# Pairing 64-row low products on the halves of TensorE's array, with other start rows, 40 warm-up turns and the u bias on VectorE

## What was changed

56 of the 64 `k` products and 36 of the 48 `v` products lose their last matmul, the one with `rl`. Two such products, in two banks, get it together in a new job (`kr`, `vr`): one takes the high context rows 0 to 63 on partitions 0 to 63, the other takes a copy of them, made by ScalarE, on partitions 64 to 127 (`CU`). Both banks are copied only after that job. The first norm's rows now come by a load that repeats them over 112 partitions; the `row` jobs, their copies and the tile of ones are gone. There are 40 identity turns in place of 30. The bias of u is added by VectorE (`ub`) from PSUM to SBUF ahead of tanh. All lists of jobs are ordered anew; only the beginning of one is shown.

```diff
-WARM_UPS = 30
+WARM_UPS = 40
+def apart(job):
+
+    kind, l = job[:2]
+    return kind == "v" and l > 0 or kind == "k" and (l > 0 or job[2] % HP >= 4)
...
 PE_WORDS = (
-    "row.0:0 v.0.1.4:1 va.0.0.0:0 v.0.0.0 row.1:2 v.0.0.4:3 v.0.0.3:4 turn.0.0:1 v.0.0.5:3 k.0.0:5 v.0.1.5:4 "
+    "va.0.0.0:0 v.0.0.0 v.0.0.2:1 v.0.0.3:2 v.0.0.4:1 turn.0.1:3 v.0.1.4:4 v.0.0.1:5 k.0.0:0 turn.0.0:6 v.0.1.5:7 "
...
+    def await_product(eng, job):
+
+        if apart(job):
+            job = (job[0] + "r",) + job[1:-1] + (job[-1] // 2,)
+        eng.wait_ge(ready[job[0]], PE_NTH[job])
...
-                    e = job[1]
-                    if e == 0:
-                        sp.dma_start(first_row, rows_in[0:1, :]).then_inc(row_in, 16)
-                    else:
-                        if e == 1:
-                            sp.wait_ge(ready["row"], PE_NTH["row", 1])
-                        load_rows(sp, e)
+                    load_rows(sp, job[1])
...
-                nc.tensor.matmul(o, rh, CT[:, b, 2, :], start=False, stop=False)
+                last = nc.tensor.matmul(o, rh, CT[:, b, 2, :], start=False, stop=False)
+                if not alone:
+                    return last
                 return nc.tensor.matmul(o, rl, CT[:, b, 2, :], start=False, stop=True)
...
+            def rest_half(b, a, tt):
+
+                return CU[64:128, b, tt] if a else CT[0:64, b, 2, tt]
...
-                if kind == "row":
-
-                    i = job[1]
-                    n = (2 * D, D)[i]
-                    pe.wait_ge(consts_set, 4)
-                    pe.wait_ge(row_in, 16)
-                    nc.tensor.matmul(o[0:T, 0:n], ones[:, :], first_row[:, 2 * D * i:2 * D * i + n], start=True, stop=True) \
-                        .then_inc(ready[kind], 1)
...
+                elif kind == "kr":
+
+                    _, l, i = job
+                    b = i // 4
+                    pe.wait_ge(ctx_copied, max(ACT_NTH["cu", x] for x in range(B)))
+                    for a in range(2):
+                        hp = 2 * i + a
+                        _, rl = wcols("ca_k", 1, hp % HP * 128, 128)
+                        last = nc.tensor.matmul(ps[:, bank_of(("k", l, hp)), 0:SP], rl[64 * a:64 * a + 64, :],
+                                                rest_half(b, a, slice(0, SP)), start=False, stop=True)
+                    last.then_inc(ready[kind], 1)
+                elif kind == "vr":
+
+                    _, l, b, t = job
+                    pe.wait_ge(ctx_copied, max(ACT_NTH["cu", x] for x in range(B)))
+                    for a in range(2):
+                        _, rl = wcols("ca_v", 1, a * HALF, HALF)
+                        last = nc.tensor.matmul(ps[0:KC, bank_of(("v", l, b, 2 * t + a)), :],
+                                                rest_half(b, a, slice(t * KC, (t + 1) * KC)), rl[64 * a:64 * a + 64, :],
+                                                start=False, stop=True)
+                    last.then_inc(ready[kind], 1)
...
-                    if which == "u":
-                        await_rows(pe, EVENTS)
-                        bias_rows(o[0:T, 0:D], BU)
...
+                elif kind == "cu":
+
+                    b = job[1]
+                    act.wait_ge(ctx_high, ACT_NTH["ctx", b, 1])
+                    copy(CU[64:128, b, :], CT[0:64, b, 2, :].bitcast(F32)).then_inc(ctx_copied, 1)
...
-                        act.wait_ge(ready["gi"], PE_NTH["gi", which, b])
-                        nc.scalar.activation(u2[:, b, :], o[0:T, 0:D], ACT.Tanh, scale=0.5).then_inc(freeing(job), 1)
+                        await_freed(act, ("gs", "u", b))
+                        nc.scalar.activation(u2[:, b, :], u2[:, b, :], ACT.Tanh, scale=0.5).then_inc(u_made, 1)
...
+                elif kind == "ub":
+
+                    b = job[1]
+                    dve.wait_ge(ready["gi"], PE_NTH["gi", "u", b])
+                    await_rows(dve, EVENTS)
+                    nc.vector.tensor_tensor(u2[:, b, :], o[0:T, 0:D], BU, ALU.add).then_inc(freeing(job), 1)
```

More of the change, by code:

```diff
@@ L71, in users @@
     if kind == "ca_v":
-        return [("v", l, b, n) for b in range(B) for n in range(i, 6, 2)]
+        return [("vr", l, b, t) if l else ("v", l, b, 2 * t + i) for b in range(B) for t in range(KT)]
+    if l or i:
+        return [("kr", l, hp) for hp in range(HP) if hp % 4 // 2 == i]
     return [("k", l, hp) for hp in range(2 * HP) if hp % HP // 4 == i]
 PE_WORDS = (
[46 rows of a table removed]
-ACT_WORDS = (
[33 rows of a table removed]
-DVE_WORDS = (
[42 rows of a table removed]
-POOL_WORDS = (
[9 rows of a table removed]
[49 rows of a table added]
+ACT_WORDS = (
[32 rows of a table added]
+DVE_WORDS = (
[43 rows of a table added]
+POOL_WORDS = (
[8 rows of a table added]
 SP_WORDS = (
[2 rows of a table removed]
[2 rows of a table added]
     "w.0.ca_o.1 w.1.ca_v.0 w.1.ca_v.1 w.0.ff_1.0 w.0.ff_1.1 w.0.ff_2.0 w.0.ff_2.1 w.1.sa_q.0 w.1.sa_q.1 w.1.ca_k.0 "
@@ L248, in holder_of @@
         return "ot", job[1], SA, job[2]
+    if job[0] == "ub":
+        return "gs", "u", job[1]
     if job[0] in ("gs", "gi", "ta"):
@@ L273, in holdings @@
         if job not in BANK:
-            assert holder_of(job) in held, job
+            assert job[0] in ("kr", "vr") or holder_of(job) in held, job
             continue
@@ L397, in xattn_program @@
     CT = sb("ctxT", [128, B, 3, SP], F32R)
+    CU = sb("ctx_upper", [128, B, SP], F32R)
     P = sb("probs", [128, P_RING, 8 * T])
@@ L405, in xattn_program @@
     ident = sb("ident", [128, 128])
-    ones = sb("ones", [1, T])
     cols = sb("vec_cols", [128, NCOLS])
@@ L413, in xattn_program @@
     stages += [stage[:, n, :] for n in range(STAGES)]
-    first_row = RW[0:1, 1, :, :].rearrange("p k d -> p (k d)")
     Gf = qT
@@ L443, in xattn_program @@
     x_in, ctx_in, cols_loaded, rows_loaded = sem("x_in"), sems("ctx_in", 2 * B), sem("cols_loaded"), sems("rows_loaded")
-    row_in, main_in = sem("row_in"), sems("main_in", SINGLE)
+    main_in = sems("main_in", SINGLE)
     half_high, half_split = sem("half_high"), sem("half_split")
     stage_in, w_high, w_split = (sems(name, OWN_STAGE + STAGES) for name in ("stage_in", "w_high_done", "w_split"))
-    ctx_high, ctx_split = sem("ctx_high"), sem("ctx_split")
-    ready = {k: sem(f"{k}_ready") for k in ("row", "qk", "sv", "ss", "st", "sp", "y", "turn", "q", "k", "v", "s", "t", "p", "f",
+    ctx_high, ctx_split, ctx_copied = sem("ctx_high"), sem("ctx_split"), sem("ctx_copied")
+    ready = {k: sem(f"{k}_ready") for k in ("qk", "sv", "ss", "st", "sp", "y", "turn", "q", "k", "kr", "v", "vr", "s", "t", "p", "f",
                                             "tT", "tk", "xt", "s1", "t1", "p1", "it", "gi", "gp")}
@@ L456, in xattn_program @@
         sem(name) for name in ("in_rows", "sums_squared", "in_var", "in_rstd", "in_centred", "in_xn"))
-    gate_in, hh_made, rp_made, gone_done, out_var, out_rstd, out_centred, y_done, y_stored = (
-        sem(name) for name in ("gate_in", "hh_made", "rp_made", "gone_done", "out_var", "out_rstd", "out_centred", "y_done", "y_stored"))
+    gate_in, hh_made, u_made, rp_made, gone_done, out_var, out_rstd, out_centred, y_done, y_stored = (
+        sem(name) for name in ("gate_in", "hh_made", "u_made", "rp_made", "gone_done", "out_var", "out_rstd", "out_centred", "y_done", "y_stored"))
     dve_step = sem("dve_step")
+    UPDATED = {job: n + 1 for n, job in enumerate(job for job in ACT_ORDER if job[:2] == ("ta", "u"))}
     MAXED = {job: n + 1 for n, job in enumerate(of_kinds(DVE_ORDER, "ss", "s", "s1"))}
@@ L485, in await_freed @@
         eng.wait_ge(freed[bank], use)
-    def await_out_row(eng, e):
-        if e == 0:
-            await_freed(eng, ("row", 1))
-        else:
-            await_rows(eng, e)
+    def await_product(eng, job):
+        if apart(job):
+            job = (job[0] + "r",) + job[1:-1] + (job[-1] // 2,)
+        eng.wait_ge(ready[job[0]], PE_NTH[job])
     def await_rows(eng, e):
-        if e == 0:
-            await_freed(eng, ("row", 0))
-        else:
-            eng.wait_ge(rows_loaded[e % 2], 16 * ((e + 1) // 2))
+        eng.wait_ge(rows_loaded[e % 2], 16 * (e // 2 + 1))
     def load_rows(eng, e):
@@ L562, in _ @@
             pool.wait_ge(consts_set, 3)
-            nc.gpsimd.memset(ones[:, :], 1.0).then_inc(consts_set, 1)
             for n in range(SINGLE):
-                pool.wait_ge(consts_set, 4 + n)
+                pool.wait_ge(consts_set, 3 + n)
                 nc.gpsimd.memset(WL[CL:128, slot_of(n), HALF:BLK].bitcast(F32), 0.0).then_inc(consts_set, 1)
-            pool.wait_ge(consts_set, 4 + SINGLE)
+            pool.wait_ge(consts_set, 3 + SINGLE)
             def power(at, var, value, done):
@@ L594, in _ @@
                     pool.wait_ge(ln_xn, DVE_NTH["norm", e, b])
-                    await_out_row(pool, e)
+                    await_rows(pool, e)
                     nc.gpsimd.tensor_tensor(X[:, b, :], X[:, b, :], RW[0:T, e % 2, ROW_OUT, :], ALU.add) \
```

(54 more changed lines are left out.)

## What the kernel has to compute

```python
for i in range(4):
    h = ln(x, ln1_g[i], ln1_b[i])
    q, k, v = split(h @ w_qkv[i], 3)                 # 256 -> 3 x 1024
    x = mha(q, k, v) @ w_sa_o[i] + b_sa_o[i] + x
    h = ln(x, ln2_g[i], ln2_b[i])
    k, v = split(ctx @ w_kv[i], 2)                   # 192 -> 2 x 1024
    x = mha(h @ w_q[i], k, v) @ w_ca_o[i] + b_ca_o[i] + x
    h = ln(x, ln3_g[i], ln3_b[i])
    x = gelu(h @ w_ff1[i] + b_ff1[i]) @ w_ff2[i] + b_ff2[i] + x
tok = ctx @ W_proj + b_proj
routed = softmax(x @ tok.T / 16) @ tok
s, n = ln(x, g_state, beta_state), ln(routed, g_input, beta_input)
u = sigmoid([s, n] @ W_u + b_u)
r = sigmoid([s, n] @ W_r + b_r)
cand = tanh([r * s, n] @ W_n + b_n)
out = ln((1 - u) * x + u * cand, g_out, beta_out)
```

## Where the time went without the edit

| what | value |
| --- | --- |
| time before, median of 3 runs | 534.49 us (534.15 to 534.75) |
| time of the profiled execution | 533.73 us |
| its span on the slowest core | 531.5 us |
| TensorE matmul (PE) busy | 515.7 us, 97% of the span |
| VectorE (DVE) busy | 374.5 us, 70% |
| ScalarE (ACT) busy | 345.5 us, 65% |
| GpSimd (POOL) busy | 148.2 us, 28% |
| PE's share of the chain that ended last | 89% |
| granted clock of the cores | 0.988 to 0.995 of full speed |

### Its profile

The page is one execution under the profiler, slowest core; times in us unless marked ns, Lnnn a source line. Parts: engine busy times, 40 slices in busy tenths (PEclk is TensorE's granted clock), DMA queues, the critical chain, the costliest instruction groups (busy, mean ns, idle before and its releaser), DMA issues.

```text
span 531.5 us, 12565 instructions; the slowest of 8 cores (528.4 to 531.8 us)
## 1 busy us (share of the span) xinstructions
PE 515.7 (97%) x4274; PEld 441.1 (83%) x4274; DVE 374.5 (70%) x757; ACT 345.5 (65%) x904; POOL 148.2 (28%) x205
## 2 busy tenths in 40 slices
PE   6999999999999999999999999999999999999994
PEld 5797887878998878778998878879898888889973
DVE  3578878785657769897658867876747756776554
ACT  5479558874649758764837748876459756873531
POOL 1123024223525250212222046245432640022210
PEclk8799999999999999999999999999999999999999
DMA  8234452323232323323352034322341212110500
GB/s 195 96 112 142 150 146 81 120 81 105 88 113 81 107 95 106 97 89 106 103 155 88 2 95 144 108 106 81 117 146 44 80 41 80 40 59 1 173 0 19
DMA packets 15183, 50.37 MB, mean 95 GB/s; under 512 B 1873, under 2 KB 2481, under 8 KB 15122
## 3 DMA queue, kind: packets, MB, share of 16 engines
q1 hardware_dynamic: 13442, 45.05, 26.5%
q10 hardware_dynamic: 1680, 4.52, 3.1%
HBM read 49.34 MB, written 0.23 MB: 93 GB/s over the span
## 4 chain that ended last, share of the span: by engine, by line
PE 89%; ACT 4%; DVE 3%; issue 2%; DMA 1%; SPq 0%; DVEq 0%; POOLq 0%; POOL 0%; ACTq 0%
PE ps L623 12%; PE ps L609 10%; PE ps L831 9%; PE ps L610 8%; PE ps L611 8%; PE ps L855 8%; PE ps L654 6%; PE ps L655 5%; PE ps L660 5%; ACT probs L961 3%; PE ps L768 2%; PE ps L641 2%; PE ps L642 2%; PE ps L630 2%; PE ps L629 2%
## 5 line engine op out<-in xcount | busy, mean ns | idle before, releaser
L585 POOL TENSOR_TENSOR w_low<-stage,w_high 128x256 fp32r<-128x256 f32 x140 | 106.8, 795 | 220.4 <-ACT w_high L951 216.6
L961 ACT ACTIVATE probs<-ps,minus_max 112x112 f32<-112x112 f32 (+1 forms) x258 | 116.5, 500 | 32.3 <-DVE minus_max L1211 30.6
L951 ACT ACTIVATE w_high<-stage 128x1024 fp32r<-128x1024 f32 x77 | 81.5, 1067 | 22.7 <-PE ps L611 7.8
L1211 DVE TENSOR_REDUCE minus_max<-ps 112x2 f32<-112x750 f32 x64 | 58.3, 931 | 27.5 <-PE ps L831 27.4
L623 PEld LDWEIGHTS ps<-ident,probs 112*125 112x125 f32 (+1 forms) x518 | 59.9, 175 | 8.7 <-issue 6.9
L623 PE MATMUL ps<-ident,probs 112*125 112x112 f32 (+1 forms) x518 | 64.5, 271 | 1.9 <-DVE probs L1222 0.8
L654 PE MATMUL ps<-hT_high,w_high 128*128 128x224 f32 x256 | 64.8, 278 | 0.9 <-issue 0.8
L655 PE MATMUL ps<-hT_high,w_low 128*128 128x224 f32 x256 | 63.8, 275 | 0.0
L961 ACT ACTIVATION_READ_ACCUMULATOR probs<-ps,minus_max 112x1 f32 x258 | 61.4, 242 | 0.0
L1147 DVE TENSOR_TENSOR w_low<-stage,w_high 128x1024 fp32r<-128x1024 f32 x42 | 52.4, 1249 | 12.4 <-ACT w_high L951 12.2
L572 POOL TENSOR_TENSOR rstd<-var_eps,minus_half 112x1 f32<-112x1 f32 x30 | 19.4, 648 | 137.2 <-DVE var_eps L1126 137.2
(11 more groups left out here) (132 smaller groups left out, 1065.8 us busy)
## 6 DMA issues: line engine op xcount, KB each, us to landing
stage<-weights SPq DMA_DIRECT2D x79, 512.0 KB, 3.9
event_rows<-rows ACTq DMA_DIRECT2D x11, 336.0 KB, 4.4
probs<-weights SPq DMA_DIRECT2D x3, 256.0 KB, 5.4
probs<-weights SPq DMA_DIRECT2D x1, 512.0 KB, 6.9
keys<-weights SPq DMA_DIRECT2D x1, 512.0 KB, 5.3
probs<-weights SPq DMA_DIRECT2D x3, 128.0 KB, 5.1
event_rows<-rows ACTq DMA_DIRECT2D x1, 384.0 KB, 3.1
values<-ctx_t SPq DMA_DIRECT2D x2, 188.0 KB, 3.6
```

Of the source, the lines that this page charges most:

```text
L585: last = nc.gpsimd.tensor_tensor(WL[:, slot_of(n), cc], stages[stage_of(n)][:, cc], WH[:, slot_of(n), cc].bitcast(F32), ALU.subtract)
L951: return nc.scalar.activation(o, i, ACT.Copy)
L961: last = nc.scalar.activation(p, s, ACT.Exp, bias=least, scale=scale, accum_out=total)
```

## Timing with the edit

The kernel now needs 0.91% less time.

The changed kernel takes 529.96 us (median of 4 runs, 528.17 to 530.21) against 534.49 us for the kernel before (3 runs, 534.15 to 534.75; a fourth, of 605.34 us, fell in a slow state of the chip and is left out). The ratio of the means, 529.58 to 534.46, is 0.9909, with a 95% interval of 0.9881 to 0.9936. That is 4.9 us faster where 9.4 had been summed up.

The account below looks back on a forecast made before the run. The prediction took TensorE, busy 97% of the span with 89% of the chain, to bound the kernel. Its terms, 6.5 + 4 + 0.9 - 2 = 9.4 us saved, gave 525.0 us, with 519.5 to 530.5 at 80%.

Parts of the forecast that it names:

- The pairs: Key and value products: 92 matmuls with the low weights become 46 half-array pairs, saving 38% of a pair, about 6.5 us.
- The start: From 8 us: ten more turns and no job waiting for the row load close PE's hole; 4 us of 6.5 counted.
- The tail: At the end: two bias matmuls of 0.43 us leave a chain on which PE has no gap, saving 0.9 us.
- Waits: At the paired products: holding two banks until a pair is done should cost 2 us in waits.

## Afterwards

### Why the prediction was right in direction and range, and where its sum went wrong

The main cause of the 4.9 us is the pairing: the last 64 rows of two context products run side by side on the two halves of the array, in place of two whole-array matmuls. With every pair run as two whole-array matmuls at the same places, and all else of the change kept, the kernel took 533.6 us, 0.9992 of the kernel before (0.9978 to 1.0005), where the changed kernel is at 0.9909; so the pairs are worth about 4.4 us. What the rest of the change wins at the start and at the end, the new order of the lists takes back in between. In what follows, "the layers" are the stretch from the first self-attention scores to the first scores of the last block, and all stretches are medians of the 8 cores of a profiled run.

The forecast was 525.0 us, with 519.5 to 530.5 as its range; 529.96 lies near the upper end. It was a sum of four terms. Three of them made the gain too large, and the time stayed inside because the range was wide.

- *The pairs, 6.5 us off.* The mechanism was right and the size too high. The pairs shorten the layers by 5.1 us (472.5 with whole-array matmuls, 467.4 with pairs). The halves do run side by side: with both members on the same half the layers are 7.2 us longer. But I took the saving of 38% as a share from score jobs, which are float32, and carried it over to float32r pairs; a float32 instruction of 376 columns holds PE for 0.32 us (1.26 us for four), a float32r one for 0.17. What a change between whole array and halves costs is a time and not a share: about 0.1 us on either side of it, in and out. A pair that stands alone between whole-array matmuls so lost 0.2 us against the two matmuls it replaced (0.90 and 0.68 us over the same stretch). That the pairs gain at all fits their places: 39 of the 46 stand next to half-array work, another pair or scores, and with them PE enters the halves 66 times in the layers, against 52 with whole-array matmuls at the same places.
- *The start, 4 us off.* This step failed. I expected 40 turns and no row job to close the hole, and about 9 us of work at half speed to shrink to half. But the first scores came only from 33.9 to 32.6 us on the median core (with a key product of 0.9 us more ahead of them), and from 35.8 to 33.4 on the latest one. At full speed PE waits for data instead: it is busy 2.73, 3.69 and 3.22 us in three windows of 4 us from 8 to 20 us on the slowest core. Nor was the hole closed: the clock was at 1.00 on all cores in the profiled run, but in three other runs with the same start it fell on 11 of 24 cores, after PE had waited 1.8 to 2.5 us for split context. With 30 turns in the changed kernel the clock fell on all cores and the time was the same, 529.19 us; with 40 turns alone in the kernel before it was 532.52, 0.9976 of before. Most of the half-speed time seems to have covered waits for weights and context that PE would have had anyway.
- *The tail, 0.9 us off.* The size came out: the stretch from the last block's scores to the end is 26.4 us before and 25.3 after, and two of the four bias pieces of 0.43 us have left the chain. But the tail was also ordered anew, with 0.4 us of other work added on balance, and no run takes out the bias alone.
- *Waits, 2 us on.* The sign was right, but the step named only part of the loss. With the pairs undone, the layers under the new order are 472.5 us against 469.6: 2.9 us more, though about 1.3 us of work has moved out of them. PE's idle time in the layers grew only from 3.7 to 4.8 us, so about 1 us of this shows as waits. The rest is time in which PE counts as busy; six more entries into the halves (52 against 46) are a part of it, and what the remainder is stays open. Holding two banks until a pair is done was not tested apart from the new order. With 30 of the pairs put into the old lists the layers grew by 28.3 us and the kernel took 563.43 us: PE sat idle for 17.3 us more, 28 of these pairs stood alone, and the clock fell in the layers on every core. The Trainium skill warns of "PSUM Pressure" in row tiling, as different row tiles write to different banks (TensorEngine Tiling (Array Packing), Gotcha 1). The longest waits in that trace are not for banks but for norms and probabilities, 5.4 and 4.5 us, which fits copies that wait for a pair and hold up what stands behind them on ScalarE and VectorE.

On the median core the terms measured are 5.1 for the pairs, 1.3 at the start, 1.1 in the tail and 2.9 lost to the order, 4.6 us in all, which is what the median end moved (529.9 - 525.3) by construction, as the stretches follow one another.

The slowest core has a loss of its own, which the forecast had not thought of. In the profiled run of the changed kernel one core of 8 ran dry near 385 us (PE busy 0.92 of 2 us) and was then granted 0.53 and 0.62 of the clock; it ended 3.4 us behind the median core. Ahead of that hole VectorE waited for a weight block that was late. To make the low part of that block later, behind the norm, did not help: the kernel took 532.33 us, and on one core ScalarE then waited 5.42 us for a load and a bank copy came late. What sets when such a load lands late on a core was not settled.

### What to carry to other kernels

Two matmuls with half of the rows, put on the two halves of the array, run in nearly the time of one, but each change between whole array and halves costs about 0.1 us on either side. At 376 columns a pair alone between whole-array matmuls loses 0.2 us: place pairs next to each other or next to other half-array work, and count the entries into the halves, not the pairs. A pair ties two outputs together; count what stands behind their copies in the in-order lists of the other engines before counting the saved matmul. When a stretch at half clock sits where data is still arriving, price it by what the engine would wait for at full clock.

### What the runs showed of the hardware that was not expected

- A pair between two other pairs costs 0.17 us for 376 columns, as one whole-array matmul does; behind a whole-array matmul it costs 0.28, between whole-array matmuls 0.36, and the matmul on either side then takes 0.1 us more.
- PE fell to half clock after a hole in the middle of the work, not only at the start: busy 0.92 of 2 us, then a granted clock of 0.53 over the next 2 us. No single gap there was longer than 0.7 us. With 30 pairs in the old lists such falls brought the cores' mean clock down to 0.978 to 0.991.
- The clock's fall at the start differs from core to core in one and the same program: with 40 turns in the kernel before, two cores had none and ended at 526.9 and 527.5 us, and one was at 0.50 for 10.2 us and ended at 533.0.
